# Cross-attention with a routed feed-forward layer: another order of the transposes on SP, and a shorter copy for the slot table

## The chip, the cores and the metric

One core of a Trainium2 chip runs the whole program in one launch. The metric is device time in microseconds (us); lower is better. Before the change the kernel takes 1777.1 us, the median of three runs (1767.52, 1777.10 and 1779.99 us). The profiled execution took 1777.09 us; its span from the first to the last instruction is 1775.3 us.

## The reference, cut to what matters

x is (16, 1024, 512) float32, that is 16,384 tokens; the context has 64 rows of 384 for each of the 16 batches. Cut to its core:

```python
x = x + xattn(layernorm(x), ctx)                     # 8 heads of 64, softmax over 64 context rows, @ Wo + bo
X = layernorm(x)                                     # "normalised rows" below
scores = sigmoid(X @ gate_w.T)                       # 32 experts
idx = top_k(scores + bias, 4)
w = take(scores, idx); w = w / sum(w)
# each expert takes its first 512 tokens, in token order; later ones are dropped
ye = (silu(xe @ W1[e]) * (xe @ W3[e])) @ W2[e]
x = x + sum_over_k(ye[token's slot] * w) + (silu(X @ sw1.T) * (X @ sw3.T)) @ sw2.T
```

## The kernel before

**Two stages.** In the token stage the 16,384 tokens go through as 128 tiles of 128 rows; in the expert stage each of 32 experts gathers its 512 tokens, computes, and adds its rows to the output. The change lies in the token stage and in the table that hands tokens over to the expert stage.

**Steps.** Every engine walks the same list of steps n = 0, 1, 2, ... and does, in an order written out by hand for that engine, what the tiles in flight need in that step. A tile's work is spread over many steps by lags: scores of tile t are made in step t + 8 (SCORES), its probabilities are split and turned in step t + 9 (MIX), the mixing matmuls run in step t + 10 (X1), the second layer norm and the turning of its normalised rows follow in step t + 13 (X2), the expert logits in step t + 14 (LOGITS). Groups of four tiles share the shared feed-forward matmuls (FFN_UP in two successive steps, FFN_DOWN in the next two) and the routing (SLOTS_AT is lag 19 after the group's first tile). So in one step n SP handles the probabilities of tile n - 9 and the normalised rows of tile n - 13. In every sixteen steps two steps (n = 16bp - 1 and 16bp + 3) also make keys and values for the next two batches (kv); both are FFN_DOWN steps.

**What is turned, and by whom.** Matmuls here contract over partitions, so two operands are turned by DMA transposes that SP issues, each as a high and a low float16 part:

- probabilities: ACT writes p_h (L686), DVE writes p_l (L1083, the rest that p_h leaves), SP turns them into pt_h and pt_l (L378); TensorE uses these in the mixing matmuls O_ps (L440) one step later;
- normalised rows: ACT makes x2 (L667, named x in the profile) and its high part x2_h (L672, named x_h), DVE the low part x2_l (L1062, x_l), SP stores x2 to HBM (L367) and turns the parts into x2t_h and x2t_l (L372); TensorE uses these in the logits R_ps (L457) one step later and in the feed-forward matmuls.

p_h, p_l, x2_h and x2_l have one buffer each. So ACT may not write the next tile's x2_h before both transposes of the tile before it have landed, and likewise DVE for x2_l; the same holds for p_h and p_l:

```python
after(act, x2_turned, t * 32)                        # ahead of x2_h, L672
after(dve, x2_turned, s13 * 32)                      # ahead of x2_l, L1062
after(act, p_turned, t * 32)                         # ahead of p_h, L686
after(dve, p_turned, s9 * 32)                        # ahead of p_l, L1083
```

**The order on the engines.** DVE's order inside a step is: routing of older groups (with the copy tok_line, L1020, in the step SLOTS_AT), the low part of the prepared weights (m_l or a_l), x2_l (L1062), the row maxima top_s (L1069), their subtraction (L1075), p_l (L1083), the sums of the exponentials (L1090), the residual (L1097) and the rest. ACT's order is: split of the next x tile (L647), m_h or a_h, x2, x2_h, a small exponential, p_h, then the softmax exponential (L695), then the rest. SP's order in a step is: the load of a turned x tile (L329), the store of x2 and the two transposes of the normalised rows, the two transposes of the probabilities, the store of finished output (L384), the load of x (L324), the store of routing weights (L391); in the last steps the loads of expert weights as well. SP issues in order: while it waits for a semaphore, nothing behind it is issued.

**The slot table.** For each token and each of its four experts POOL scatters a line of 16 integers (64 bytes) to a table in HBM (L764, L826); the index of the line is the slot, and what the expert stage reads is the line's first integer, the token's number. The lines come from tok_line, which DVE fills for one group of four tiles at a time: sixteen copies of the token number for each (L1020). At the start POOL fills the table with a number past the last token (fill, an iota), and SP writes it out when fill_set says so.

Of the kernel before, what the change touches and what calls it, by code (L numbers as in the profile page):

```python
# [132 lines left out]
def tokens_and_experts(nc, x, xT, ctxT, wqT, wk, wv, wo, bo, gateT, bias, w1, w3, w2, sw1T, sw3T, sw2T, out, x2aug, table):  # L133
    stack = ExitStack()
    with stack:
# [98 lines left out]

        wk_loaded, wv_loaded, wo_loaded, wq_loaded = sem("wk_loaded"), sem("wv_loaded"), sem("wo_loaded"), sem("wq_loaded")
        bo_loaded, ffn_loaded, down_loaded, fill_stored = sem("bo_loaded"), sem("ffn_loaded"), sem("down_loaded"), sem("fill_stored")
        zero_set, fill_set, const_set, ident_set = sem("zero_set"), sem("fill_set"), sem("const_set"), sem("ident_set")
        head_set, mean_set, wq_ready, bo_hi_set, bo_ready = sem("head_set"), sem("mean_set"), sem("wq_ready"), sem("bo_hi_set"), sem("bo_ready")
        down_ready = sem("token_down_ready")

# [67 lines left out]
        with nc.Block() as block:  # L308
            @block.sync
            def _(sp):  # L310
                def load_context(bp):
                    for b in range(2):
                        sp.dma_start(ctx_sb[:, :, b, :], ctx_batches[2 * bp + b]).then_inc(ctx_loaded, 16)

                def load_tokens(g, k):
                    r = g % XRING
                    after(sp, out_stored[r][k], (g // XRING) * 16)
                    if g == 2 and k == 0:
                        sp.wait_ge(fill_stored, (2 * PAD // P + 1) * 16)
                        sp.wait_ge(down_ready, 1)  # L320
                    if g == 3 and k == 0:
                        sp.wait_ge(bo_ready, 1)
                        sp.wait_ge(wq_ready, PAIRS)
                    sp.dma_start(x_pair(g, k), x_pairs[2 * g + k]).then_inc(x_loaded[r][k], 16)  # L324

                def load_turned(t):
                    after(sp, xt_hi, t - 1)
                    after(sp, xt_lo, t - 1)
                    sp.dma_start(xt[:, t % 2, :, :], xT[t]).then_inc(xt_loaded[t % 2], 16)  # L329

                def set_up():
                    load_context(0)
                    sp.dma_start(wk_sb[:, :, :], wk.rearrange("(c p) d -> p c d", p=P)).then_inc(wk_loaded, 16)
                    sp.dma_start(wqc[:, :, :], wqT.rearrange("(c p) d -> p c d", p=P)).then_inc(wq_loaded, 16)
                    for r in (0, 32):
                        sp.dma_start(bo_raw[r:r + 1], bo.rearrange("(a d) -> a d", a=1)).then_inc(bo_loaded, 16)
                    sp.dma_start(wv_sb[:, :, :], wv.rearrange("(c p) d -> p c d", p=P)).then_inc(wv_loaded, 16)
                    load_turned(0)
                    sp.dma_start(wo_sb[:, :, :], wo.rearrange("(c p) d -> p c d", p=P)).then_inc(wo_loaded, 16)
                    for g in range(2):  # L340
                        for k in range(2):
                            load_tokens(g, k)
                    sp.dma_start(gate_sb[:, :, :], gateT.rearrange("(c p) e -> p c e", p=P)).then_inc(ffn_loaded, 16)
                    sp.dma_start(bias_sb[:, :], bias).then_inc(ffn_loaded, 16)
                    sp.dma_start(up_sb[:, :, 0:I], sw1T.rearrange("(c p) i -> p c i", p=P)).then_inc(ffn_loaded, 16)
                    sp.dma_start(up_sb[:, :, I:2 * I], sw3T.rearrange("(c p) i -> p c i", p=P)).then_inc(ffn_loaded, 16)
                    sp.dma_start(down_raw, sw2T.rearrange("(c p) d -> p c d", p=P)).then_inc(down_loaded, 16)
                    sp.wait_ge(zero_set, 1)
                    for r in range(TOKENS, TOKENS + PAD, P):
                        sp.dma_start(x2aug[r:r + P, :], zrow).then_inc(fill_stored, 16)  # L350
                        sp.dma_start(out[r:r + P, :], zrow[:, 0:D]).then_inc(fill_stored, 16)
                    sp.wait_ge(fill_set, 1)
                    sp.dma_start(table.rearrange("(e p c) l -> p e (c l)", e=E, p=P),
                                 fill.rearrange("p (e c) -> p e c", e=E)).then_inc(fill_stored, 16)

                def step(n):
                    t = at(n, XT_LOAD)
                    if t:
                        load_turned(t)
                    for bp in range(1, PAIRB):  # L360
                        if n == 16 * bp - 4:
                            sp.wait_ge(kv_done, bp * 2)
                            load_context(bp)
                    t = at(n, X2)
                    if t is not None:
                        sp.wait_ge(x2_done, t + 1)
                        sp.dma_start(x2_tiles[t][:, 0:D], x2[:, t % 2, :]).then_inc(x2_stored[t % 2], 16)  # L367
                        g, i = t // 4, t % 4
                        after(sp, u_done, g * 4 - 6)
                        for n_lo, part, turned in ((x2_hi, x2_h, x2t_h), (x2_lo, x2_l, x2t_l)):  # L370
                            sp.wait_ge(n_lo, t + 1)
                            sp.dma_start_transpose(turned[:, g % 2, :, i * P:(i + 1) * P], part[:, :]).then_inc(x2_turned, 16)  # L372
                    t = at(n, MIX)
                    if t is not None:
                        after(sp, o_done, t - 1)
                        for split, part, turned in ((p_hi, p_h, pt_h), (p_lo, p_l, pt_l)):
                            sp.wait_ge(split, t + 1)
                            sp.dma_start_transpose(turned[:, t % 2, :, :], part[:, :]).then_inc(p_turned, 16)  # L378
                    for k in range(2):
                        g = group_at(n, OUT + k)  # L380
                        if g is not None:
                            sp.wait_ge(g_free, g * 4 + 3 + k)
                            sp.wait_ge(u_free, g * 4 + 3 + k)
                            sp.dma_start(out_pairs[2 * g + k], x_pair(g, k)).then_inc(out_stored[g % XRING][k], 16)  # L384
                    q = pair_at(n, X_LOAD)
                    if q is not None and q >= 4:
                        load_tokens(q // 2, q % 2)
                    g = group_at(n, W_STORE)
                    if g is not None:
                        sp.wait_ge(w_ready, g + 1)  # L390
                        sp.dma_start(w_groups[g][:, :, D:ROW], wfull[:, g % 2]).then_inc(w_stored[g % 2], 16)  # L391
                    for e in range(EARLY_SETS):
                        if n == TILES + 8 + 2 * e:
                            sp.wait_ge(prep_done, B * 8)
                            load_weights(sp, e)
                    for e in range(EARLY_SETS, WEIGHT_SETS):
                        if n == TILES + 14 + (e - EARLY_SETS) // 3:
                            sp.wait_ge(scores_done, TILES)
                            sp.wait_ge(o_done, TILES)
                            load_weights(sp, e)  # L400

                set_up()
                for n in range(STEPS):
                    step(n)
                for r in range(2):
                    sp.wait_ge(w_stored[r], GROUPS // 2 * 16)
                sp.wait_ge(scattered[0], GROUPS // 2 * 256)
                sp.wait_ge(scattered[1], (GROUPS // 2 - 1) * 256)
                experts_sync(sp, filed)
# [340 lines left out]
            def _(pool):  # L750
# [17 lines left out]
                def step(n):  # L768
# [17 lines left out]
                    if t is not None:  # L786
# [10 lines left out]
                                   base=0, pattern=[[-1, P]], channel_multiplier=1).then_inc(ident_set, 1)  # L797

                pool.iota(fill.rearrange("p (e c l) -> p e c l", e=E, l=LINE), [[0, E], [1, CAP // P], [0, LINE]], base=TOKENS,
                          channel_multiplier=CAP // P).then_inc(fill_set, 1)  # L800
                pool.memset(earlier[:, :], 0.0).then_inc(const_set, 1)
                pool.wait_ge(const_set, 1)

# [35 lines left out]
            def _(dve):  # L839
# [177 lines left out]
                def slot_list(g):  # L1017
                    dve.wait_ge(spread, g * 4 + 4)
                    after(dve, scattered[g % 2], (g // 2) * 256)
                    dve.tensor_copy(tok_line[:, g % 2], tok[:, 4 * g:4 * g + 4].unsqueeze(2).to_broadcast([P, 4, LINE])).then_inc(slots_ready, 1)  # L1020
                    dve.tensor_scalar(slot[:, g % 2, :, :], slot_f[:, :, 0:TOP], -1.0, TOPSLOT, ALU.mult,
                                      ALU.add).then_inc(slots_ready, 1)

# [113 lines left out]
                dve.memset(head0[:, :].bitcast(F32), 0.0)  # L1137
                dve.memset(bo_parts[:, :].bitcast(F32), 0.0).then_inc(head_set, 1)
                dve.memset(biased[:, :, :], ABSENT)
                dve.wait_ge(head_set, 1)  # L1140
                dve.wait_ge(mv_set, 1)
                dve.memset(head0[0:1, 0:DH].bitcast(F32), 1.0)
# [398 lines left out]
```

## Time and profile before

| | |
|---|---|
| median of three runs | 1777.1 us |
| profiled execution, and its span | 1777.09 us, 1775.3 us |
| PE (matmuls) busy | 1654.0 us, 93% of the span |
| PEld (weight loads) busy | 1039.8 us, 59% |
| DVE busy | 1388.3 us, 78% |
| ACT busy | 1074.8 us, 61% |
| POOL busy | 1256.7 us, 71% |
| TensorE clock granted, mean | 0.972 of full speed |

How to read it: the engines' busy times cover all stages, and the share of an engine in one stage can differ much from its share of the span. The token stage lasts to about 1250 us, and the expert stage's matmuls begin about 1310 us. The rows below come from the page's views: stretches of time (windows), groups of instructions by source line, waits, single instructions in order of time (timeline), and the chain of work that ended last.

### The profile page before, as it was taken

To read this page: it belongs to the slowest core of one execution; us is meant where nothing else is said; L and a number is where in the kernel's file an instruction comes from. 1 tells how busy PE (TensorE), PEld (TensorE's weight loads), DVE (VectorE), ACT (ScalarE), POOL (GpSimd) and SP (SyncE) were. 2 spreads that over 40 slices of the span, in tenths; PEclk is the share of its full clock that TensorE was granted. 3 is DMA by queue.
4 is the path that set the end of the run, shared out by engine and by line. 5 is a ranking of instruction groups with operands and counts; after the bars stand their busy time and mean duration, and the time that the engine had idled before them with its cause. 6 is when DMAs were issued, how large, how long until landed. Compare 5 with 4: busy or idle time off the path is not lost. (4 is left out here: it accounts for less than half of the span.)

```text
span 1775.3 us, 31711 instructions
## 1 busy us (share of the span) xinstructions
PE 1654.0 (93%) x8928; PEld 1039.8 (59%) x8928; DVE 1388.3 (78%) x3486; ACT 1074.8 (61%) x2376; POOL 1256.7 (71%) x1105
## 2 busy tenths in 40 slices
PE   6999999999999999999999999999749999999990
PEld 4666666666666666666666666655325555555550
DVE  5679888987998898799889879999626777777770
ACT  5677776767777676777767777775314444444440
POOL 2337767776776777777777777778767878778864
PEclk8999999999999999999999999999869999999996
DMA  7547866665676667568666666766769999999885
GB/s 253 147 129 167 193 167 158 174 168 149 169 185 167 157 176 166 152 171 182 169 154 174 164 154 176 177 171 132 203 174 247 230 219 240 213 214 191 167 137 71
DMA packets 474531, 311.00 MB, mean 175 GB/s; under 512 B 338672, under 2 KB 381426, under 8 KB 474356
## 3 DMA queue, kind: packets, MB, share of 16 engines
q1 hardware_dynamic: 429300, 239.03, 52.3%
q0 software_dynamic: 45056, 69.93, 20.6%
q8 instruction: 73, 1.20, 0.3%
q14 instruction: 102, 0.84, 0.2%
HBM read 135.06 MB, written 110.17 MB: 138 GB/s over the span
## 5 line engine op out<-in xcount | busy, mean ns | idle before, releaser
L764 POOL DMA_INDIRECT slot_table<-tok_line,slot x496 | 526.1, 1061 | 139.8 <-issue 133.2
L773 POOL TENSOR_TENSOR xt_l<-xt,xt_h 128x512 fp32r<-128x512 f32 x128 | 165.3, 1292 | 162.2 <-ACT xt_h L647 162.2
L695 ACT ACTIVATE prob<-S_ps,rs 128x512 f32<-128x512 f32 x128 | 88.1, 688 | 259.7 <-DVE S_ps L1075 252.3
L425 PE MATMUL S_ps<-a_h,xt_h 128*128 128x512 f32 x512 | 222.5, 435 | 2.4 <-DVE m_l L1049 2.4
L440 PE MATMUL O_ps<-m_h,pt_h 128*128 128x512 f16 x512 | 196.2, 383 | 8.5 <-DMA pt_l<-p_l 8.4
L425 PE MATMUL S_ps<-a_h,xt_l 128*128 128x512 f32 x512 | 201.9, 394 | 0.0
L425 PE MATMUL S_ps<-a_l,xt_h 128*128 128x512 f32 x512 | 201.6, 394 | 0.0
L440 PE MATMUL O_ps<-m_h,pt_l 128*128 128x512 f16 x512 | 194.8, 380 | 0.0
L440 PE MATMUL O_ps<-m_l,pt_h 128*128 128x512 f16 x512 | 194.6, 380 | 0.0
L788 POOL TENSOR_TENSOR prob<-prob,rsum 128x512 f32<-128x512 f32 x128 | 135.6, 1059 | 81.3 <-DVE rsum L1111 80.4
L1300 POOL DMA_INDIRECT out<-ye,idx_far x80 | 126.0, 1575 | 53.5 <-issue 28.1
L425 PEld LDWEIGHTS S_ps<-a_h,xt_h 128*128 128x128 f32 x512 | 97.7, 191 | 31.9 <-issue 11.9
L1417 ACT ACTIVATE xe_h<-TE_ps 128x512 f16<-128x512 f32 x128 | 75.8, 593 | 62.1 <-PE TE_ps L1351 62.1
L1463 DVE TENSOR_TENSOR xe_l<-TE_ps,xe_h 128x512 f16<-128x512 f32 x128 | 87.9, 687 | 32.3 <-ACT xe_h L1417 30.3
L1062 DVE TENSOR_TENSOR x_l<-x,x_h 128x512 f16<-128x512 f32 x128 | 91.1, 712 | 27.7 <-ACT x_h L672 27.6
L1399 ACT ACTIVATE the<-GE_ps 128x512 f32<-128x512 f32 x64 | 38.2, 597 | 122.2 <-PE GE_ps L1325 122.2
L425 PEld LDWEIGHTS S_ps<-a_l,xt_h 128*128 128x128 f32 x512 | 97.4, 190 | 24.3 <-issue 7.4
L1365 PE MATMUL YE_ps<-down_w,he_h 128*128 128x512 f32 x256 | 110.8, 433 | 0.6 <-DVE he_l L1457 0.6
L425 PEld LDWEIGHTS S_ps<-a_h,xt_l 128*128 128x128 f32 x512 | 96.9, 189 | 21.4
L1351 PE MATMUL TE_ps<-ident_r,rows 128*128 128x128 f32 x512 | 67.4, 256 | 41.5 <-DMA rows<-x2aug,idx_near 22.1
L1471 DVE TENSOR_SCALAR ye<-YE_ps,rows 128x512 f32<-128x512 f32 x128 | 95.3, 745 | 10.8 <-PE YE_ps L1365 9.2
L667 ACT ACTIVATE x<-xr,nb,rs 128x512 f32<-128x512 f32 x128 | 102.9, 804 | 0.0
(204 smaller groups left out, 4756.2 us busy)
## 6 DMA issues: line engine op xcount, KB each, us to landing
xt<-in_xT SPq DMA_DIRECT2D x128, 256.0 KB
xr<-in_x SPq DMA_DIRECT2D x64, 512.0 KB, 3.9
x2aug<-x SPq DMA_DIRECT2D x128, 256.0 KB
out<-xr SPq DMA_DIRECT2D x64, 512.0 KB, 3.3
up_more<-in_w SPq DMA_DIRECT2D x36, 256.0 KB, 5.3
slot_table<-tok_line,slot POOLq DMA_INDIRECT x512, 4.0
up_w<-in_w SPq DMA_DIRECT2D x28, 256.0 KB, 4.9
down_more<-in_w SPq DMA_DIRECT2D x18, 256.0 KB, 6.4
```

The source lines that it names most:

```text
L425: last = pe.matmul(S_ps[t % 2][:, :], left[:, kc, :], right[:, b % 2, kc, :], start=(m == 0), stop=(m == 3 * KD - 1))
L440: last = pe.matmul(O_ps[:, :], left[:, t % 2, p, :], right[:, b % 2, p, :], start=(m == 0), stop=(m == 3 * PAIRS - 1))
L667: act.activation(x2[:, t % 2, :], x_tile(t), ACT.Identity, bias=nb2[:, q % 2, t % 2:t % 2 + 1], scale=rs[:, (q + LATER) % 2, 1, t % 2:t % ...
L695: act.activation(prob[:, t % 2, :, :], S_ps[t % 2][:, :].rearrange("p (h j) -> p h j", h=H), ACT.Exp, scale=rs[:, q % 2, 0, t % 2:t % 2 + ...
L764: pool.indirect_dma_start(table, bass.IndirectOffsetOnAxis(ap=slot[:, g % 2, i, q:q + 1], axis=0), tok_line[:, g % 2, i, :], None, bounds_ ...
L773: pool.tensor_tensor(xt_l[:, t % 2, :, :], xt[:, t % 2, :, :], xt_h[:, t % 2, :, :].bitcast(F32), ALU.subtract).then_inc(xt_lo, 1)
L788: pool.tensor_tensor(prob[:, t % 2, :, :], prob[:, t % 2, :, :], rsum[:, :].unsqueeze(2).to_broadcast([P, H, SKV]), ALU.mult).then_inc(pro ...
L1062: dve.tensor_tensor(x2_l[:, :], x2[:, s13 % 2, :], x2_h[:, :], ALU.subtract).then_inc(x2_lo, 1)
L1300: pool.indirect_dma_start(out, bass.IndirectOffsetOnAxis(ap=index(e, c), axis=0), ye[:, e % 4, c, :], None, bounds_check=TOKENS + PAD - 1, ...
L1365: last = pe.matmul(YE_ps[i % 2][:, :], part[:, e % 2, c, i * P:(i + 1) * P], down_w[:, e % 2, c, :], start=(n == 0), stop=(n == 2 * KI - 1))
L1463: dve.tensor_tensor(xe_l[dst], TE_ps[i % 2][:, :].rearrange("p (c t) -> p c t", c=KD), xe_h[dst], ALU.subtract).then_inc(t_lo, 1)
L1471: dve.tensor_scalar(ye[:, e % 4, i, :], YE_ps[i % 2][:, :], w, None, ALU.mult).then_inc(y_read, 1)
```

## The change

SP turns the probabilities of tile n - 9 first in a step, and only then stores and turns the normalised rows of tile n - 13. The copy that fills tok_line writes one integer for each line in place of sixteen; the other fifteen are set to zero once, at the start, by a new instruction on DVE, with a semaphore line_set that DVE itself waits on. POOL's iota of the fill pattern now counts on zero_set, and SP waits for its fourth increment in place of fill_set.

```diff
-                    sp.wait_ge(fill_set, 1)
+                    sp.wait_ge(zero_set, 4)
...
+                    t = at(n, MIX)
+                    if t is not None:
+                        after(sp, o_done, t - 1)
+                        for split, part, turned in ((p_hi, p_h, pt_h), (p_lo, p_l, pt_l)):
+                            sp.wait_ge(split, t + 1)
+                            sp.dma_start_transpose(turned[:, t % 2, :, :], part[:, :]).then_inc(p_turned, 16)
                     t = at(n, X2)
                     if t is not None:
                         sp.wait_ge(x2_done, t + 1)
...
                         for n_lo, part, turned in ((x2_hi, x2_h, x2t_h), (x2_lo, x2_l, x2t_l)):
                             sp.wait_ge(n_lo, t + 1)
                             sp.dma_start_transpose(turned[:, g % 2, :, i * P:(i + 1) * P], part[:, :]).then_inc(x2_turned, 16)
-                    t = at(n, MIX)
-                    if t is not None:
-                        after(sp, o_done, t - 1)
-                        for split, part, turned in ((p_hi, p_h, pt_h), (p_lo, p_l, pt_l)):
-                            sp.wait_ge(split, t + 1)
-                            sp.dma_start_transpose(turned[:, t % 2, :, :], part[:, :]).then_inc(p_turned, 16)
...
-                          channel_multiplier=CAP // P).then_inc(fill_set, 1)
+                          channel_multiplier=CAP // P).then_inc(zero_set, 1)
...
-                    dve.tensor_copy(tok_line[:, g % 2], tok[:, 4 * g:4 * g + 4].unsqueeze(2).to_broadcast([P, 4, LINE])).then_inc(slots_ready, 1)
+                    dve.tensor_copy(tok_line[:, g % 2, :, 0:1], tok[:, 4 * g:4 * g + 4].unsqueeze(2)).then_inc(slots_ready, 1)
...
+                dve.memset(tok_line[:, :, :, :], 0).then_inc(line_set, 1)
+                dve.wait_ge(line_set, 1)
```

## Rows read from the trace of the kernel before

**Rows 1.** Stretch of the token stage: PE, PEld, DVE, ACT, POOL busy; clock, DMA share, GB/s.

```profile
260.00:1060.00 800.00, 799.99 (x4459) 511.25 (x4458) 693.14 (x1938) 574.78 (x1344) 595.53 (x537) 1.00 0.67 167
```

**Rows 2.** Groups by line, 260 to 1060 us: count; busy us, mean ns; idle before.

```profile
L672 ACT ACTIVATE x_h<-x 128x512 f16<-128x512 f32 x82 | 51.7, 630 | 2.6
```

**Rows 3.** Waits of PE over the span: us in total, times, longest.

```profile
PE O_ps L440 <- DMA pt_l<-p_l: 8.4, 7, 3.1
...
PE R_ps L457 <- DMA x2t_l<-x_l: 4.0, 3, 1.5
```

**Rows 4.** Waits of SP's queue over the span, longest in total first.

```profile
SPq L367 <- ACT x L667: 248.3, 118, 5.3
```

**Rows 5.** Timeline of SP: start us, us, instruction (first a store of x2).

```profile
626.43 0.33 SPq L367 DMA_DIRECT2D x2aug<-x  x1
...
629.77 1.21 SPq L378 DMA_TRANSPOSE pt_h<-p_h  x1
631.03 1.27 SPq L378 DMA_TRANSPOSE pt_l<-p_l  x1
```

**Rows 6.** Timeline of DVE, three steps: the copy, then x2_l and p_l of each.

```profile
626.90 0.89 DVE L1020 COPY tok_line<-tok 128x64 int32<-128x64 int32 x1
627.78 0.68 DVE L1062 TENSOR_TENSOR x_l<-x,x_h 128x512 f16<-128x512 f32 x1
...
629.70 0.68 DVE L1083 SCALAR_TENSOR_TENSOR p_l<-prob,p_h 128x512 f16<-128x512 f32 x1
...
636.11 0.67 DVE L1062 TENSOR_TENSOR x_l<-x,x_h 128x512 f16<-128x512 f32 x1
...
638.58 0.68 DVE L1083 SCALAR_TENSOR_TENSOR p_l<-prob,p_h 128x512 f16<-128x512 f32 x1
644.31 0.69 DVE L1062 TENSOR_TENSOR x_l<-x,x_h 128x512 f16<-128x512 f32 x1 [0.62 <-ACT x_h L672]
...
646.25 0.68 DVE L1083 SCALAR_TENSOR_TENSOR p_l<-prob,p_h 128x512 f16<-128x512 f32 x1
```

**Rows 7.** Timeline of ACT: x2_h of the second and third of these steps.

```profile
634.82 0.63 ACT L672 ACTIVATE x_h<-x 128x512 f16<-128x512 f32 x1
...
643.65 0.63 ACT L672 ACTIVATE x_h<-x 128x512 f16<-128x512 f32 x1
```

**Rows 8.** Timeline of PE: first mixing matmul and first logits matmul of two steps.

```profile
635.05 0.39 PE L440 MATMUL O_ps<-m_h,pt_h 128*128 128x512 f16 x1
...
637.65 0.18 PE L457 MATMUL R_ps<-gate_sb,x2t_h 128*128 128x32 bf16 x1
...
643.41 0.39 PE L440 MATMUL O_ps<-m_h,pt_h 128*128 128x512 f16 x1
...
646.01 0.18 PE L457 MATMUL R_ps<-gate_sb,x2t_h 128*128 128x32 bf16 x1
```

**Rows 9.** Chain that ended last: two transposes from issue to landing (start us, us).

```profile
1249.04 2.84 DMA pt_l<-p_l
...
1269.15 2.83 DMA x2t_l<-x_l
```

**Rows 10.** Timeline of SP at the end of the token stage: two transposes.

```profile
1242.45 1.26 SPq L378 DMA_TRANSPOSE pt_l<-p_l  x1
...
1256.17 1.50 SPq L372 DMA_TRANSPOSE x2t_l<-x_l  x1
```

**Rows 11.** Timeline of PE there: the matmuls that waited for those two.

```profile
1245.02 0.39 PE L440 MATMUL O_ps<-m_h,pt_h 128*128 128x512 f16 x1 [3.07 <-DMA pt_l<-p_l]
...
1259.89 0.19 PE L457 MATMUL R_ps<-gate_sb,x2t_h 128*128 128x32 bf16 x1 [1.54 <-DMA x2t_l<-x_l]
```

**Rows 12.** Waits of DVE over the span: its first long one, at the start.

```profile
DVE xr L1146 <- DMA wqc<-in_wqT: 7.2, 1, 7.2
```

**Rows 13.** Source line of the copy: count, ns minimum, median, maximum.

```profile
L1020 DVE COPY tok_line<-tok x32: 195/890/1053, 122.0 to 1289.2; 128x64 int32<-128x64 int32 x32
```

**Rows 14.** Timeline of POOL beside the copy of rows 6.

```profile
626.45 1.28 POOL L781 TENSOR_TENSOR ht_l<-hid,ht_h 128x512 fp32r<-128x512 f32 x1
```

More of the change, by code:

```diff
@@ L236, in tokens_and_experts @@
         bo_loaded, ffn_loaded, down_loaded, fill_stored = sem("bo_loaded"), sem("ffn_loaded"), sem("down_loaded"), sem("fill_stored")
-        zero_set, fill_set, const_set, ident_set = sem("zero_set"), sem("fill_set"), sem("const_set"), sem("ident_set")
+        zero_set, line_set, const_set, ident_set = sem("zero_set"), sem("line_set"), sem("const_set"), sem("ident_set")
         head_set, mean_set, wq_ready, bo_hi_set, bo_ready = sem("head_set"), sem("mean_set"), sem("wq_ready"), sem("bo_hi_set"), sem("bo_ready")
```

## The prediction

> **What bounds the kernel now.** I read first the stretch from 260 to 1060 us [rows 1]: PE is busy 799.99 of 800 us at the full granted clock, DVE 693, ACT 575. So in the token stage the matmuls set the pace, and an edit elsewhere can win nothing there; it can only lose, by making PE wait. In these 800 us ACT makes 82 parts x2_h [rows 2], one a step, so a step lasts 9.76 us on average. Second, PE's waits over the whole span [rows 3]: 8.4 us for turned probabilities and 4.0 us for turned rows, all at the ramps at either end, since the middle has no idle time. These 12.4 us are the ceiling of what another order of the transposes can give back. Third, SP's own waits [rows 4]: SP stands 248 us for x2, about 2 us in each of 118 steps, so its queue has room. What it turns next matters through who waits for the landing.
>
> Steps are not equal. Two mixing matmuls a short step apart start at 635.05 and 643.41, 8.36 us [rows 8]. Short are the FFN_DOWN steps without kv: of every sixteen steps eight are FFN_DOWN steps, two of them hold kv, so six are short, two pairs and two singles. The other ten then last (16 x 9.76 - 6 x 8.36) / 10 = 10.6 us.
>
> **The change part by part.**
>
> *Probabilities first.* Each step SP moves one store and two transposes of normalised rows behind pt_h and pt_l, and so behind the wait for p_l, which DVE writes only after x2_l, top_s and the subtraction. Today x2t_l goes out as soon as x2_l is there. Afterwards a ring closes over one step, because x2_h has one buffer: x2_h of a tile, x2_l, p_l, pt_l, store, x2t_h, x2t_l, its landing, x2_h of the next tile. Its length:
> - start of x2_h to start of x2_l: 643.65 to 644.31, 0.66 us [rows 6, 7];
> - start of x2_l to end of p_l: 2.60, 3.15 and 2.62 us in the three steps shown, mean 2.79 [rows 6];
> - end of p_l to issue of x2t_l: pt_l 1.27, store 0.33, x2t_h priced as pt_h at 1.21, and four hand-overs of 0.05 (630.98 to 631.03), 3.01 us [rows 5];
> - landing, from issue to consumer: 2.84 and 2.83 in the chain [rows 9], 2.57 and 3.72 as the two ends (1242.45 to 1245.02, 1256.17 to 1259.89) [rows 10, 11]. No row shows x2t_l in its new place, behind pt_l and a store; I take the mean of the four, 3.0.
>
> The sum is 9.46 us, between 8.84 and 10.54 with the ends of both spread terms. That is 0.3 under the mean step and 1.1 over a short one. So the ring lags through short steps and catches up about 1.1 us in each long one.
>
> I carry it through the pair of rows 6 to 8; tiles A, B, C are those of the three x2_l. Without a lag: A's p_l ends at 630.38, x2t_l is issued at 633.39 and lands at 636.39. B's x2_h moves from 634.82 to 636.39, its x2_l from 636.11 to 637.05, its p_l ends at 640.20 in place of 639.26. pt_l lands at 643.25 and the mixing matmul at 643.41 is served with 0.16 to spare; B's x2t_l lands at 646.21 and the logits due at 646.01 wait 0.20. C's x2_h comes 2.56 late. Two long steps take back 2.3 of that, so the next short step begins with a lag of about 0.3, more where p_l takes 3.15. With 0.7 at A the same sum gives waits of 0.54 and 0.36, together 0.90; with landings of 3.3 besides, 1.50; with 2.57 none. A late landing costs and an early one gives nothing back, so I take 0.9 for a pair: 16 pairs in 128 steps, 14.4 us. Singles: 16 at 0.2 (nothing without a lag), 3.2 us. Before the feed-forward matmuls begin every step is at most as long as a short one: about five such steps with tiles in the ring, at 1.1 less the spare, 4 us.
>
> *What it gives.* pt_l no longer waits behind x2t_l. In rows 5 it goes out at 631.03, and p_l ended at 630.38, so 0.6 us is to be had. Of the 8.4 us at the ramps I take 5 back; at the end of the token stage x2t_l is later by about as much as pt_l is earlier, and logits wait there already [rows 11], 1 us. Net -4, between -8 and 0.
>
> *What moves along.* Behind x2t_l stand the output store, the loads of x and xt, the weight store; they go out some 2.3 us later (SP was free at 632.30, now at 634.6). What they bring is used a step or more later, so I cost them at nothing; without that cover they would add at most these 2.3 us once, as a shift.
>
> *The short copy.* The copy of rows 6 runs 626.90 to 627.79 beside a POOL operation that ends at 627.73 [rows 14]; its median is 890 ns, its minimum 195 ns [rows 13]. It ends when POOL does. I take nothing: the new copy waits as well. At the other end it finishes 0.7 us earlier, in the first step of a pair, just ahead of x2_l. The Trainium skill, page SBUF — State Buffer, section "Who interferes with whom", says that a DVE copy in its two-port mode and a GpSimd instruction exclude each other for the whole instruction, which speaks against any gain from fewer elements; the rows agree, as far as the old copy goes, and by that rule the sum stays as it is.
>
> *The start.* The memset of tok_line stands in DVE's 7.2 us wait for a load [rows 12]; uncovered it would cost no more than one copy, 0.9 us. The iota and SP's wait for it are the same event under another name: nothing.
>
> **Sum.** 14.4 + 3.2 + 4 - 4 = +17.6 us. The profiled execution took 1777.09 us (span 1775.3 and 1.8 around it), equal to the median of the runs, 1777.1; so 1794.7, told as 1795 us. A measurement of this kernel can tell about 1%, 17.8 us, from no change, and the forecast lies on that line.
>
> **Rivals.**
> - *Not slower: the ring fits.* Price: landings of 2.57 in the new place. The ring is then 9.03 us, the carry above gives PE no wait, and only the gain at the ramps is left: 1773 us. For it: 2.57 was measured on a transpose of the same queue, and x2t_l now comes later in the step, when loads issued at its end have drained. Against it: the two rows of the chain, and 3.72. It decides where landing and p_l together stay under 5.4 us.
> - *The ring is the bound.* With landings of 3.72 the ring is 10.2 us, 0.4 over the mean step, and every one of some 110 steps pays: +46, 1823 us. The same price comes if late x2_l also delays the feed-forward chain on DVE. Against it: 3.72 was seen at the end, where expert weights and output share the queue.
> - *The copy is freed.* If four numbers no longer wait for POOL, A's x2_l starts up to 0.7 earlier, the lag in a pair falls from 0.7 to 0 and its cost from 0.9 to 0.2: -11, 1784 us. Against it: rows 13 and 14, and that the copy is still a copy of integers within SBUF.
> - *Faster by over 1%.* It would take more than PE's 12.4 us of waits for transposes.
>
> **How the numbers follow.** Forecast (a few tenths to 1.5 us for each pair, +6 to +32): 0.62. Ring fits: 0.20. Ring is the bound: 0.10. Copy freed: 0.08. The likeliest case reaches from 1783 to 1809; with the others the range is 1771 to 1828. Slower by over 1%: a bit over half of the forecast's share (0.36) and the ring as bound (0.10), with 0.02 for delays not seen here, 0.48. Faster by over 1%: 0.05, for a gain that I have not found. Within 1%: 0.47.
>
> **What would show it.** In the changed kernel, 260 to 1060 us: PE no longer full, and 4 to 15 us of it idle before R_ps or O_ps with x2t_l or pt_l named as the releaser; ACT's x2_h with idle time released by the landing of x2t_l, which it does not have now (2.6 us in 82) [rows 2]; SP's wait for x2 gone and a wait for p_l in its place; steps of 9.8 us or more. The copy near 0.2 us would confirm its rival. Wrong I am if x2_h never waits, or if PE is full and the time still differs.

## The result, and the profile after

The changed kernel takes 1831.1 us (median of nine runs, 1823.2 to 1834.6) against 1775.6 us for the kernel before: a ratio of 1.0316, 95% interval 1.0293 to 1.0339, some 55 us. Forecast were 1795 us, at most 1828.

The profiled execution has a span of 1827.0 us, 51.7 more than before. Read by the starts of single matmuls in the two traces, the steps between the first scores matmul of tile 16 and that of tile 120 went from 9.651 to 10.064 us, 43 us in all. The last tiles of the token stage and the way to the first transposes of the expert stage add 13 us; the stretch up to tile 16 is longer by 0.5 us, and the expert stage came out 4.5 us shorter. (Its length in the traces of this study lies between 454 and 464 us.)

The same stretch as in [rows 1] (columns: stretch, its length, then PE, PEld, DVE, ACT and POOL busy with their counts, clock, DMA share, GB/s):

```profile
260.00:1060.00 800.00, 779.52 (x4294) 490.19 (x4293) 657.01 (x1862) 549.04 (x1293) 573.50 (x519) 1.00 0.67 162
```

PE has 20.5 us without work, at the same full clock; DMA moves no more bytes a second than before (162 GB/s against 167). The waits inside this stretch (us in total, times, longest) say for what:

```profile
ACT x_h L672 <- DMA x2t_l<-x_l: 70.0, 57, 2.8
...
PE R_ps L457 <- DMA x2t_l<-x_l: 11.6, 18, 1.5
...
PE O_ps L440 <- DMA pt_l<-p_l: 7.6, 12, 0.9
```

x2_h, which had 2.6 us of idle time there before [rows 2], now waits 70.0 us for the landing of the transpose before it. Over the whole span it is 121.8 us, and PE waits 28.5 us for x2t_l and 25.3 us for pt_l, against 4.0 and 8.4 in [rows 3]:

```profile
ACT x_h L672 <- DMA x2t_l<-x_l: 121.8, 91, 3.9
...
PE R_ps L457 <- DMA x2t_l<-x_l: 28.5, 33, 3.4
...
PE O_ps L440 <- DMA pt_l<-p_l: 25.3, 29, 3.5
```

Between tiles 16 and 120 PE has 32.2 us without work, nearly all of it before R_ps and O_ps. Of the other 10.7 us by which that stretch grew, 9.6 are longer busy time of those two groups.

SP's own waits over the span:

```profile
SPq L368 <- ACT p_h L686: 175.9, 125, 2.8
...
SPq L369 <- DVE p_l L1083: 150.1, 128, 1.9
...
SPq L373 <- ACT x L667: 3.5, 2, 2.4
```

The 248.3 us for x2 of [rows 4] have gone to 3.5, and in their place SP stands for p_h and p_l.

**Two turns of the ring**, from the timelines of the engines (start us, us, instruction; in brackets the idle time before it). They are the same two steps as the pair of [rows 6, 7, 8]. ACT, three parts x2_h:

```profile
645.98 0.63 ACT L672 ACTIVATE x_h<-x 128x512 f16<-128x512 f32 x1
...
655.56 0.63 ACT L672 ACTIVATE x_h<-x 128x512 f16<-128x512 f32 x1 [1.41 <-DMA x2t_l<-x_l]
...
666.12 0.63 ACT L672 ACTIVATE x_h<-x 128x512 f16<-128x512 f32 x1 [2.37 <-DMA x2t_l<-x_l]
```

DVE, the copy, and x2_l and p_l of two steps:

```profile
646.33 0.83 DVE L1020 COPY tok_line<-tok 128x4 int32<-128x4 int32 x1
...
647.14 0.68 DVE L1062 TENSOR_TENSOR x_l<-x,x_h 128x512 f16<-128x512 f32 x1
...
649.07 0.68 DVE L1083 SCALAR_TENSOR_TENSOR p_l<-prob,p_h 128x512 f16<-128x512 f32 x1
...
656.22 0.69 DVE L1062 TENSOR_TENSOR x_l<-x,x_h 128x512 f16<-128x512 f32 x1 [0.70 <-ACT x_h L672]
...
658.71 0.68 DVE L1083 SCALAR_TENSOR_TENSOR p_l<-prob,p_h 128x512 f16<-128x512 f32 x1
```

SP, from pt_l to x2t_l in the same two steps:

```profile
649.78 1.19 SPq L369 DMA_TRANSPOSE pt_l<-p_l  x1
651.02 0.57 SPq L373 DMA_DIRECT2D x2aug<-x  x1
651.69 1.22 SPq L378 DMA_TRANSPOSE x2t_h<-x_h  x1
652.95 1.26 SPq L378 DMA_TRANSPOSE x2t_l<-x_l  x1
...
659.43 1.19 SPq L369 DMA_TRANSPOSE pt_l<-p_l  x1
660.67 0.57 SPq L373 DMA_DIRECT2D x2aug<-x  x1
661.34 1.22 SPq L378 DMA_TRANSPOSE x2t_h<-x_h  x1
662.60 1.84 SPq L378 DMA_TRANSPOSE x2t_l<-x_l  x1
```

PE, the mixing matmul and the logits that came late:

```profile
662.21 0.39 PE L440 MATMUL O_ps<-m_h,pt_h 128*128 128x512 f16 x1 [0.71 <-DMA pt_l<-p_l]
...
666.09 0.19 PE L457 MATMUL R_ps<-gate_sb,x2t_h 128*128 128x32 bf16 x1 [1.11 <-DMA x2t_l<-x_l]
```

First turn: x2_h at 645.98, x2_l at 647.14, p_l ends at 649.75, pt_l goes out at 649.78 and x2t_l at 652.95, the next x2_h starts at 655.56: 9.58 us. In the second turn the x2_l comes sooner (0.66 us after x2_h), p_l ends 3.17 us after it, and the landing takes 3.52: 10.56 us. Both are well over 8.36 us, what such a short step took before [rows 8], and PE waits 0.71 us for the second turn's pt_l and 1.11 for its x2t_l. In 90 steps (tiles 20 to 109), with every start and end read from the trace:

| term of the ring | forecast | mean after |
|---|---|---|
| start of x2_h to start of x2_l | 0.66 | 0.92 |
| start of x2_l to end of p_l | 2.79 | 2.79 |
| end of p_l to issue of x2t_l | 3.01 | 3.29 |
| issue of x2t_l to landing, and ACT's start on it | 3.0 | 2.88 |
| sum | 9.46 | 9.88 |
| step, before and after | 9.76 (before) | 9.65 before, 10.06 after |

In these 90 steps the mean step is 10.08 us. The 0.20 over the ring come from 19 long steps in which x2_h starts later than the landing allows; in the other 71 the landing releases it.

The loss does not fall on every step. Of the 104 between tiles 16 and 120, 54 last as long as before within 0.1 us, while the 14 right behind a pair of short steps carry 25.4 of the 43 us. In the 33 short steps among the 90 the ring takes 9.79 us in the mean, and PE's step took 8.30 before; in the 57 long ones it takes 9.94, and PE's step took 10.50.

### The profile page after: what moved, and what is told of

It reads as the page before. It is cut to its first block, busy times and chain, and to the rows that moved or that the text cites. A ratio compares the mean times of both kernels' runs of the same rounds, so it can differ in the third digit from the quotient of the medians.

```text
span 1827.0 us, 31712 instructions
## 1 busy us (share of the span) xinstructions
PE 1670.6 (91%) x8928; PEld 1035.7 (57%) x8928; DVE 1369.6 (75%) x3487; ACT 1067.5 (58%) x2376; POOL 1254.0 (69%) x1105
## 3 DMA queue, kind: packets, MB, share of 16 engines
q0 software_dynamic: 45056, 69.93, 20.5%
## 4 chain that ended last, share of the span: by engine, by line
DVE 21%; DMA 19%; issue 17%; PE 16%; SPq 14%; POOL 5%; ACT 5%; DVEq 0%; POOLq 0%; ACTq 0%
DMA x2t_l<-x_l 11%; SPq L378 5%; SPq L369 4%; DMA out<-ye,idx_far 4%; POOL out L1302 4%; DVE top_s L1069 3%; DVE x_l L1062 3%; DVE p_l L1083 3%; PE S_ps L425 2%; ACT x_h L672 2%; PE O_ps L440 2%; SPq L373 2%; PE GE_ps L1327 2%; PE UE_ps L1327 2%; POOL rows L1290 2%
## 5 line engine op out<-in xcount | busy, mean ns | idle before, releaser
L764 POOL DMA_INDIRECT slot_table<-tok_line,slot x496 | 525.9, 1060 | 145.2 <-issue 134.1
L440 PE MATMUL O_ps<-m_h,pt_h 128*128 128x512 f16 x512 | 196.7, 384 | 25.5 <-DMA pt_l<-p_l 25.3
L672 ACT ACTIVATE x_h<-x 128x512 f16<-128x512 f32 x128 | 80.7, 630 | 124.3 <-DMA x2t_l<-x_l 121.8
L440 PEld LDWEIGHTS O_ps<-m_h,pt_h 128*128 128x128 f16 x512 | 50.1, 98 | 110.5 <-DMA pt_l<-p_l 39.5
L1465 DVE TENSOR_TENSOR xe_l<-TE_ps,xe_h 128x512 f16<-128x512 f32 x128 | 87.8, 687 | 30.5 <-ACT xe_h L1419 28.5
```

Source lines behind the costliest of these rows:

```text
L440: last = pe.matmul(O_ps[:, :], left[:, t % 2, p, :], right[:, b % 2, p, :], start=(m == 0), stop=(m == 3 * PAIRS - 1))
L672: act.activation(x2_h[:, :], x2[:, t % 2, :], ACT.Copy).then_inc(x2_hi, 1)
L764: pool.indirect_dma_start(table, bass.IndirectOffsetOnAxis(ap=slot[:, g % 2, i, q:q + 1], axis=0), tok_line[:, g % 2, i, :], None, bounds_ ...
L1465: dve.tensor_tensor(xe_l[dst], TE_ps[i % 2][:, :].rearrange("p (c t) -> p c t", c=KD), xe_h[dst], ALU.subtract).then_inc(t_lo, 1)
```

## Experiments

The theory: the ring over one step, closed by the order on SP because x2_h and x2_l have one buffer, is the bound of the token stage. The rivals: the edits of the slot table carry some of the loss, or the transposes and loads land later in the new order and PE waits for the data itself. "Changed" is the changed kernel; each ratio is to the kernel before, timed on the same chip.

**One half at a time.** The new order alone, with the copy, the fill and its wait as they were (the diff is to the changed kernel):

```diff
...
-                    dve.tensor_copy(tok_line[:, g % 2, :, 0:1], tok[:, 4 * g:4 * g + 4].unsqueeze(2)).then_inc(slots_ready, 1)
+                    dve.tensor_copy(tok_line[:, g % 2], tok[:, 4 * g:4 * g + 4].unsqueeze(2).to_broadcast([P, 4, LINE])).then_inc(slots_ready, 1)
...
```

> The kernel before with the new order on SP alone; the slot table's copy stays at sixteen integers per line. Theory (the ring over one step, closed through p_l because x2_h and x2_l have one buffer, sets the token stage): 1831 us, within 5 of the changed kernel; x2_h (ACT) loses about 120 us before the landing of x2t_l, and a step lasts 10.05 us. Rival (the copy, the memset or the wait at the start carry a part of the loss): under 1820 us, by as much as they carry; all of it would be 1776.

Measured: 1830.4 us, ratio 1.0313 (1.0275 to 1.0350); x2_h waits 121.3 us for x2t_l, and the steps last 10.05 us. The other half, the edits of the slot table with SP's order put back (the block for MIX behind the one for X2 again):

> The changed kernel with SP's order put back: what is left is the copy of one integer per line, the memset and the wait for them. Theory: 1776 us, within 5 of the kernel before, and the copy still lasts about 0.85 us in the median, since it ends with the operation of POOL beside it. Rival (these edits carry a part of the loss): above 1785 us, up to 1831 if they carry all.

Measured: 1773.6 us, ratio 0.9983 (0.9963 to 1.0003). The order carries the whole loss. The copy's source line (ns minimum, median, maximum) reads, in the kernel with this half alone:

```profile
L1020 DVE COPY tok_line<-tok x32: 171/866/1039, 121.8 to 1289.0; 128x4 int32<-128x4 int32 x32
```

With a sixteenth of the numbers the median is 866 ns against 890 in [rows 13].

**The buffer cut.** Two buffers each for x2_h and x2_l, so that a tile waits for the landing of the tile two before it:

```diff
-                        after(act, x2_turned, t * 32)
-                        act.activation(x2_h[:, :], x2[:, t % 2, :], ACT.Copy).then_inc(x2_hi, 1)
+                        after(act, x2_turned[t % 2], t // 2 * 32)
+                        act.activation(x2_h[t % 2][:, :], x2[:, t % 2, :], ACT.Copy).then_inc(x2_hi, 1)
...
-        waste = sb("waste", [P, 3, D], BF16)
+        waste = sb("waste", [P, 3, D], mybir.dt.float8e4)
```

> The changed kernel, with two buffers each for x2_h and x2_l, used in turn; room for them comes from a scratch output of ACT in 8 bits, of which only the row sums are used. The ring now closes over two steps, 10 us against 19.5, and nothing else moves: SP issues the same transposes in the same order. Theory: 1766 to 1782 us, PE busy above 798 of 800 us between 260 and 1060, and x2_h waits for x2t_l under 10 us in all. Rival 1 (the transposes or the loads behind them land later in the new order, and PE waits for the data itself, R_ps for x2t_l): it stays above 1815 us. Rival 2 (both): between 1790 and 1815.

> The kernel before with the same two buffers and the same scratch output in 8 bits: what these edits do by themselves. Both theories: 1776 us, within 8 of the kernel before, since there x2_h waits for no landing (2.6 us in 82 steps).

Measured: 1782.4 us in the new order, ratio 1.0029 (1.0011 to 1.0047), and 1774.5 us in the old one, ratio 0.9990 (0.9969 to 1.0011). Both figures of the first miss what the theory gave by a little: 0.4 us above 1782, and PE busy 797.9 us, not above 798. In the stretch of [rows 1], new order with two buffers:

```profile
260.00:1060.00 800.00, 797.90 (x4445) 509.10 (x4443) 686.57 (x1935) 571.67 (x1338) 590.36 (x536) 1.00 0.70 167
```

and its waits there:

```profile
ACT waste L607 <- DMA xr<-in_x: 25.4, 21, 3.0
...
PE R_ps L460 <- DMA x2t_l<-x_l: 2.1, 3, 1.1
```

SP issues the same transposes in the same order, with the same waits ahead of them, and of 55 us about 48 are gone: that part of the loss came through the buffer. No line names x2_h waiting for a landing any more. Some 8 us (0.4%) against the control remain; ACT now waits for loads of x, which SP issues behind the transposes. PE waits 12.5 us for x2t_l over the span, 2.6 in the control, but only 3.2 for pt_l, 12.4 in the control. Up to the first matmul of the expert stage the two traces differ by 2.2 us. What makes the 8 us was not tried and stays open.

**The ring shorter and longer.** Three kernels leave the buffers alone and move one or two DMAs on SP. First the store, out of the ring to behind it:

```diff
                         sp.wait_ge(x2_done, t + 1)
-                        sp.dma_start(x2_tiles[t][:, 0:D], x2[:, t % 2, :]).then_inc(x2_stored[t % 2], 16)
...
                             sp.dma_start_transpose(turned[:, g % 2, :, i * P:(i + 1) * P], part[:, :]).then_inc(x2_turned, 16)
+                        sp.dma_start(x2_tiles[t][:, 0:D], x2[:, t % 2, :]).then_inc(x2_stored[t % 2], 16)
```

> The changed kernel with the store of x2 moved behind the two transposes of the normalised rows, so that between pt_l and x2t_l only x2t_h is issued. The store takes 0.57 us and 0.10 to the next instruction there, so the ring falls from about 10.0 to 9.35 us, under the mean step of 9.65 to 9.76 but still above a short step of 8.36. Theory: most of the loss goes, 1780 to 1800 us, and x2_h waits for x2t_l still in and after short steps, 15 to 60 us in all. Rival (the transposes land late because of what shares their queue, the bytes being the same): above 1820 us.

Measured: 1796.9 us, ratio 1.0137 (1.0096 to 1.0178), steps of 9.78 us; x2_h waits 62.8 us over the span, a little over the 60 forecast. From the issue of pt_l to that of x2t_l it is 2.59 us in place of 3.26: moving one store of 0.57 us and its hand-over wins back some 32 us (1.0316 less 1.0137 of the time).

Second, the load of a turned x tile put into the ring, and issued sooner than now:

```diff
-                    t = at(n, XT_LOAD)
-                    if t:
-                        load_turned(t)
...
                             sp.dma_start_transpose(turned[:, t % 2, :, :], part[:, :]).then_inc(p_turned, 16)
+                    t = at(n + 1, XT_LOAD)
+                    if t:
+                        load_turned(t)
                     t = at(n, X2)
```

> The changed kernel with the load of a turned x tile taken from the start of SP's step to the place between pt_l and the store of x2, and issued for the tile of the next step there, so that it goes out some 4 us earlier than now and no data comes later. It adds its own issue of 0.5 to 0.6 us to the ring and nothing else. Theory: every one of about 110 steps is 0.5 to 0.65 us longer, 10.6 us in the mean: 1880 to 1905 us. Rival (the loads behind the transposes are what comes late): no slower than the changed kernel, 1825 to 1835 us.

Measured: 1897.1 us, ratio 1.0711 (1.0657 to 1.0766). From pt_l to x2t_l it is 3.86 us, 0.60 more, and the steps last 10.58 us, 0.52 more, though each of these loads goes out some 5 us earlier, counted back from its tile's scores. The waits in the stretch of [rows 1]:

```profile
ACT x_h L672 <- DMA x2t_l<-x_l: 121.1, 64, 3.8
...
PE R_ps L457 <- DMA x2t_l<-x_l: 42.7, 39, 2.8
```

Third, everything that needs no p_l goes ahead of the wait for it:

```diff
-                        for split, part, turned in ((p_hi, p_h, pt_h), (p_lo, p_l, pt_l)):
...
+                        sp.dma_start_transpose(pt_h[:, u % 2, :, :], p_h[:, :]).then_inc(p_turned, 16)
...
+                        sp.dma_start(x2_tiles[t][:, 0:D], x2[:, t % 2, :]).then_inc(x2_stored[t % 2], 16)
...
+                        sp.dma_start_transpose(x2t_h[:, g % 2, :, i * P:(i + 1) * P], x2_h[:, :]).then_inc(x2_turned, 16)
...
+                        sp.wait_ge(p_lo, u + 1)
+                        sp.dma_start_transpose(pt_l[:, u % 2, :, :], p_l[:, :]).then_inc(p_turned, 16)
...
+                        sp.dma_start_transpose(x2t_l[:, g % 2, :, i * P:(i + 1) * P], x2_l[:, :]).then_inc(x2_turned, 16)
```

> The changed kernel with SP's order in a step pt_h, store, x2t_h, pt_l, x2t_l: what may go ahead of the wait for p_l does, and x2t_l follows pt_l at once. The ring (x2_h, x2_l, p_l, pt_l, x2t_l, landing) falls to about 8.0 to 8.1 us, under the short step too. Theory: no step pays, 1766 to 1782 us, x2_h waits under 10 us in all. Rival (a transpose of normalised rows behind the wait for p_l lands too late for the logits whatever the ring): R_ps keeps its 28 us of waits for x2t_l, above 1800 us.

Measured: 1787.7 us, ratio 1.0081 (1.0053 to 1.0110), above the theory's range and far under the rival's. R_ps waits only 4.7 us for x2t_l, so that rival is out; but x2_h still waits 40.4 us. The trace shows what the expectation had left out: pt_h, the store and x2t_h run one behind the other from the end of p_h, and pt_l stands for them 0.76 us in the mean after p_l has ended. With that the ring is 8.4 us where x2_l follows x2_h at once and about 8.8 in the mean, not 8.1: over a short step of 8.36 [rows 8]. With two buffers besides:

> The interleaved order (pt_h, store, x2t_h, pt_l, x2t_l) together with the two buffers for x2_h and x2_l. In the interleaved order alone x2_h still waited 40 us for x2t_l, since pt_l stood 0.76 us behind the end of p_l for the store and x2t_h ahead of it, which makes that ring about 8.7 us, over a short step. Theory (that ring is why it came out 15 us slower): 1766 to 1780 us, x2_h waits under 10 us. Rival (pt_l and x2t_l land late by what shares their queue): it stays at 1783 to 1791 us, PE waiting 20 us for pt_l as before.

Measured: 1781.8 us, ratio 1.0022 (1.0007 to 1.0038), 2 us above the theory's range, and x2_h no longer waits for x2t_l. About 10 of the 15 us were the ring (0.0081 less 0.0022 of the time). PE keeps 14.9 of its 17.6 us of waits for pt_l over the span, so for the rest the rival may hold; that is not shown, as the old order with two buffers has 12.4 us of them and loses nothing.

**The order of the engines.** The ring needs p_l to stand behind x2_h. First p_l alone is moved ahead of x2_l on DVE:

```diff
+                    if s9 is not None:
+                        dve.wait_ge(p_hi, s9 + 1)
...
                     if s13 is not None:
                         dve.wait_ge(x2_hi, s13 + 1)
...
-                    if s9 is not None:
-                        dve.wait_ge(p_hi, s9 + 1)
```

> The changed kernel with p_l moved ahead of x2_l in DVE's step; p_h stays behind x2_h on ACT, so the ring still closes, by way of p_h and pt_h: x2_h to p_h 0.54 to 0.73, p_h 0.61, pt_h 1.30 to the issue of pt_l, 3.26 to the issue of x2t_l, 2.88 to the next x2_h, in all 8.6 to 8.8 us in place of about 10.0. Theory: as with the interleaved order, whose ring is about as long: 1780 to 1795 us, and x2_h waits 20 to 60 us. Rival (the ring does not go through DVE's order, the loss is in the transfers): no change, 1825 to 1835 us.

Measured: 1842.1 us, ratio 1.0374 (1.0340 to 1.0407): a miss for both. x2_h's waits fell from 121.8 to 16.1 us, so the ring was eased, by more than expected, and the kernel is slower still. In the stretch of [rows 1] its waits are:

```profile
DVE p_l L1062 <- ACT p_h L686: 51.5, 40, 2.2
DVE sums L1090 <- ACT prob L695: 46.3, 79, 0.8
...
PE G_ps L477 <- issue: 13.0, 10, 2.0
...
ACT x_h L672 <- DMA x2t_l<-x_l: 5.4, 10, 1.1
```

DVE now waits for p_h at the head of its chain, and again for the exponential in every step: p_l had stood between the subtraction and the sums, and had covered ACT's exponential. Next p_h goes ahead of x2 on ACT as well:

```diff
+                        act.activation(p_h[:, :], prob[:, t % 2, :, :].rearrange("p h j -> p (h j)"), ACT.Copy,
+                                       scale=P_SCALE).then_inc(p_hi, 1)
...
                     t = at(n, X2)
...
-                        act.activation(p_h[:, :], prob[:, t % 2, :, :].rearrange("p h j -> p (h j)"), ACT.Copy,
-                                       scale=P_SCALE).then_inc(p_hi, 1)
```

> The changed kernel with p_h ahead of x2 and x2_h on ACT and p_l ahead of x2_l on DVE, the order that SP now has. Nothing of a step's probabilities stands behind x2_h any more, so there is no ring through p_l; x2t_l goes out about 2.5 to 3 us later than in the kernel before, and x2_h had 4.3 us to spare there. Theory: the loss is gone, 1766 to 1780 us, x2_h waits under 10 us in all; with pt_l earlier its 8.4 us of waits at the ramps may shrink. Rival (x2t_l, behind both probabilities, is too late for the logits): R_ps waits 15 us or more for x2t_l, above 1785 us.

Measured: 1797.5 us, ratio 1.0117 (1.0088 to 1.0146): a miss again. Neither ring nor logits are to blame, x2_h waits for no landing in the stretch and PE for no transpose, yet PE has 8.6 us without work:

```profile
260.00:1060.00 800.00, 791.42 (x4386) 501.98 (x4385) 669.09 (x1912) 560.27 (x1322) 591.11 (x530) 1.00 0.66 165
```

Its waits there:

```profile
DVE sums L1090 <- ACT prob L695: 47.1, 79, 0.8
...
PE G_ps L477 <- issue: 7.2, 10, 1.2
```

Among the waits of ACT and DVE, what these two kernels have in common and no other has is the first: 47.1 us in 79 steps, 0.6 in each (6.9 in 42 before the change, and no more in any other kernel). So x2_l was put into the gap that p_l had left:

```diff
                         dve.scalar_tensor_tensor(p_l[:, :], prob[:, s9 % 2, :, :].rearrange("p h j -> p (h j)"), P_SCALE,
                                                  p_h[:, :], ALU.mult, ALU.subtract).then_inc(p_lo, 1)
-                    if s13 is not None:
-                        dve.wait_ge(x2_hi, s13 + 1)
...
                     roots(n, 3)
...
+                    if s13 is not None:
+                        dve.wait_ge(x2_hi, s13 + 1)
```

> As the kernel with the probabilities first on ACT, DVE and SP, but on DVE x2_l stands in p_l's old place, between the subtraction and the sums of the exponentials, so that something again covers ACT's exponential: there DVE stood idle 47 us in 79 steps between 260 and 1060 us for it, and the kernel came out 21 us slower than before without x2_h waiting. Theory (no ring is left, and those 0.6 us of DVE in each step were the whole rest): 1764 to 1780 us, the wait of the sums for the exponential back under 10 us in that stretch, PE above 798 of 800. Rival (x2t_l, behind both probabilities and the store, lands too late): R_ps or x2_h waits for x2t_l and it stays above 1785 us.

Measured: 1774.6 us, ratio 0.9993 (0.9975 to 1.0011). In the stretch PE is full, and the wait is back to what it was:

```profile
260.00:1060.00 800.00, 800.00 (x4456) 511.29 (x4456) 690.26 (x1936) 575.82 (x1342) 598.07 (x536) 1.00 0.67 166
```

And its waits there:

```profile
DVE sums L1090 <- ACT prob L695: 6.8, 41, 0.2
...
ACT x_h L679 <- DMA x2t_l<-x_l: 0.5, 1, 0.5
```

That the place of x2_l on DVE carried those 21 us is shown; that they came through the uncovered exponential is the reading of the two lines. This kernel has SP's new order to the letter and costs nothing against the kernel before. It gains nothing that can be told either: over the span PE's wait for pt_l fell to 0.8 us from the 8.4 of [rows 3], while its wait for x2t_l rose to 9.5 from 4.0. No kernel of the study is faster than the one before by more than its interval.

## Why the prediction was wrong, step by step

- **Where it would hurt: right.** The ring, its single buffer and its way through p_l were named, and so were x2_h's wait for x2t_l, PE's waits for x2t_l and pt_l, and SP's wait for p_l in place of that for x2 (its wait for p_h, 175.9 us, was not named). The two-buffer kernels show that all but some 8 us of the loss came through that buffer.
- **The ring's length: the step that failed.** The prediction took 9.46 us "between 8.84 and 10.54" and concluded "0.3 under the mean step". Measured are 9.88, which is 0.2 over the mean step of 9.65. Two terms were too small, by 0.28 and 0.26. The store was priced from [rows 5], where it follows a wait, at 0.33 and 0.05; behind a transpose it takes 0.57 and 0.10. And x2_h to x2_l was taken from the one step of [rows 6, 7] in which DVE was idle; the mean is 0.92, as DVE is often still at older work, the copy of the slot table among it, and the second step of the same rows has 1.29 (634.82 to 636.11). The landing was 0.12 too long and took back a part.
- **The step it was held against** was too long as well: 82 parts in 800 us gave 9.76 us; by the scores of tiles 16 and 120 a step was 9.65.
- **What followed: the price of a pair.** The prediction had the ring 1.1 over a short step and 1.1 under a long one; measured it is 1.5 over the one and 0.6 under the other, so the long steps take back too little. The loss still falls where the carry put it. Between tiles 16 and 112 a pair of short steps, with the long ones up to the next, costs 2.4 us in place of 0.9, and a single one 0.5 in place of 0.2; in the pair worked out, with 0.54 and 0.36 us, PE waits 0.71 and 1.11. So the picture was right and its size was not. The rival of the ring as the bound came near in its price (0.4 a step, +46, chance 0.10), but by luck: the mean step did grow by 0.41 us, while "every one of some 110 steps pays" did not happen, and the landings were 2.88 in the mean, not 3.72.
- **The carry for a ring that fits in the mean** was low as well: with the store last, the terms sum to about 9.3 us, under the mean step, and the kernel is 24.9 us slower, where the prediction gave 17.6 for 9.46.
- **PE's idle time**, forecast at 4 to 15 us in the stretch, was 20.5, with the releasers named.
- **What it gives at the ramps**, -4 us, did not come: outside the stretch of [rows 1] PE waits 17.7 us for pt_l, not less than the 8.4 of before, and 16.9 for x2t_l. Where the ring is cut, by two buffers or by the engines following SP's order, PE's wait for pt_l does shrink, and x2t_l takes most or all of it back.
- **The copy: right.** In the timelines above it starts at 646.33 and ends at 647.16; POOL's operation beside it ends at 647.13. So it is with 30 of the 32 copies of the changed kernel: each ends 0.03 us behind a POOL operation that ran when it started. The two that met none took 0.17 us. The copy's median is 0.85 us, which rules out the rival that had it freed. The operation beside the copy shown:

```profile
645.86 1.27 POOL L781 TENSOR_TENSOR ht_l<-hid,ht_h 128x512 fp32r<-128x512 f32 x1
```

The Trainium skill, page SBUF — State Buffer, section "Who interferes with whom", has a DVE copy in its two-port mode and a GpSimd instruction shut each other out for the whole instruction; these rows agree.
- **The start, the memset and the moved DMAs** at nothing: right for the slot table's half (0.9983), while the loads' lateness does show, though what it costs does not: ACT waits for loads of x 7.6 us in the stretch of [rows 1], and 25.4 with two buffers.

## What to carry to other kernels

Before two instructions are swapped on an issuing queue, follow every buffer that the queue's transfers free back to its next writer: if that writer leads, through the queue's new order, to the same transfer again, the sum of that loop, taken from rows in which its engines and its queue are at work and not from idle ones, is what a step must leave room for. A loop that comes out near the mean step is to be treated as a loss, since it need only be longer than the short steps: here one of 9.3 us against 9.65 cost 25 us. When the order changes on one engine, change it on the engines that feed it too, and look at what the moved instruction used to cover.

## What the runs showed of the hardware

How long SP's queue is held by a direct DMA went with what stood ahead of it. The store of x2 took 0.34 us in the mean of 90 steps in the kernel before, where it follows a wait, and 0.57 in the changed kernel, right behind a transpose. In the kernel with the load in the ring, where it stands behind that load, it took 0.44; one step of it:

```profile
650.03 1.29 SPq L366 DMA_TRANSPOSE pt_l<-p_l  x1
651.41 0.52 SPq L329 DMA_DIRECT2D xt<-in_xT  x1
651.98 0.43 SPq L373 DMA_DIRECT2D x2aug<-x  x1
652.51 1.28 SPq L378 DMA_TRANSPOSE x2t_h<-x_h  x1
```

From its issue to ACT's start on its landing, x2t_l took 2.54 to 2.78 us in 66 of the 90 steps of the changed kernel and 3.34 to 4.67 in 22. What makes the late ones late is not shown.
